# Deformable convolution and token layer on one core: where the running sum lies, and when the next image is prepared

**Profile.** One profiled execution on the slowest core, in us unless ns is written; L12 is line 12 of the kernel. 1 busy time (PEld: TensorE's weight loads), 2 busy tenths in 40 slices (PEclk: granted clock), 3 DMA queues, 4 the chain that ended last, 5 costly groups with the idle time before them and its releaser, 6 DMA issues.

```text
span 4269.5 us, 69598 instructions
## 1 busy us (share of the span) xinstructions
PE 3340.9 (78%) x21394; PEld 2548.5 (60%) x21394; DVE 2927.1 (69%) x7370; ACT 1742.0 (41%) x3521; POOL 2378.1 (56%) x1974
## 2 busy tenths in 40 slices
PE   5879877887779887877577769998988888886751
PEld 2655656566555666666355547776777666775540
DVE  3967878677876887887477777666777777752222
ACT  2544544444444554454223224444444444432320
POOL 2776778777886787876233343334344544433234
PEclk9999999999999999999787779999999999988985
DMA  6988998899889999897311124444555555456754
GB/s 234 355 321 317 371 360 320 313 354 379 334 295 338 357 355 348 345 357 299 101 50 50 50 78 139 141 140 135 162 164 162 172 167 169 149 179 203 213 175 141
DMA packets 454643, 991.94 MB, mean 232 GB/s; under 512 B 76340, under 2 KB 253940, under 8 KB 453128
## 3 DMA queue, kind: packets, MB, share of 16 engines
q0 software_dynamic: 192000, 675.39, 42.9%
q1 hardware_dynamic: 262280, 312.11, 23.1%
HBM read 825.79 MB, written 161.52 MB: 231 GB/s over the span
## 4 chain that ended last, share of the span: by engine, by line
PE 18%; DVE 12%; issue 8%; POOL 6%; ACT 3%; DMA 3%; SPq 2%; DVEq 0%; ACTq 0%; POOLq 0%
PE py L1680 4%; PE ph L1671 3%; DMA w<-in_w 2%; PE fa L1723 2%; POOL slots L1102 2%; PE ga L1827 2%; POOL got L1144 2%; DVE prob L1503 1%; PE ga L1814 1%; DVE ln_stats L1433 1%; PE fa L1705 1%; DVE top L1502 1%; DVE prob L1500 1%; PE pt L1654 1%; POOL ln_rs L1114 1%
## 5 line engine op out<-in xcount | busy, mean ns | idle before, releaser
L320 POOL DMA_INDIRECT rows<-table,idx_all x1152 | 1484.9, 1289 | 499.1 <-issue 271.8
L489 DVE SCALAR_TENSOR_TENSOR mixed_sb<-rows,wts_all,mixed_sb 128x256 f32<-128x256 f32 x3456 | 1405.2, 480 | 406.1 <-ACT mixed_sb L348 399.8
L651 PE MATMUL ps_conv<-sampled,weights 128*128 128x256 f32 x4608 | 1132.9, 390 | 1.9 <-ACT conv_sb L364 1.3
L651 PEld LDWEIGHTS ps_conv<-sampled,weights 128*128 128x128 f32 x4608 | 860.0, 197 | 105.1 <-issue 5.2
L348 ACT ACTIVATE mixed_sb<-rows,wts_all 128x256 f32<-128x256 f32 x1152 | 553.3, 504 | 528.7 <-DMA rows<-table,idx_all 518.8
L638 PE MATMUL ps_turn<-ident,mixed_sb 128*128 128x128 f32 x2304 | 388.8, 293 | 357.5 <-DVE mixed_sb L489 356.7
L638 PEld LDWEIGHTS ps_turn<-ident,mixed_sb 128*128 128x128 f32 x2304 | 259.2, 146 | 571.9 <-DVE mixed_sb L489 553.0
L1114 POOL TENSOR_TENSOR ln_rs<-ln_var,c_power 128x4 f32<-128x4 f32 x64 | 65.8, 1029 | 773.6 <-DVE ln_var L1439 773.1
L1144 POOL DMA_INDIRECT got<-results,cidx x256 | 254.1, 992 | 323.9 <-DVE cidx L1585 226.0
L1322 DVE TENSOR_TENSOR ys<-py,b 128x256 f32<-128x256 f32 x288 | 121.9, 423 | 434.8 <-PE py L1680 396.5
L1680 PE MATMUL py<-w,hid_t 128*128 x1152 | 318.8, 401 | 46.4 <-DVE ys L1322 38.8
(11 more groups left out here) (188 smaller groups left out, 4402.9 us busy)
## 6 DMA issues: line engine op xcount, KB each, us to landing
w<-in_w SPq DMA_DIRECT2D x288, 256.0 KB
xs<-slots SPq DMA_DIRECT2D x288, 128.0 KB
results<-ys SPq DMA_DIRECT2D x288, 128.0 KB, 3.0
table<-tok SPq DMA_DIRECT2D x68, 512.0 KB, 8.5
rows<-table,idx_all POOLq DMA_INDIRECT x1152, 6.7
raw<-in_x SPq DMA_DIRECT2D x8, 2048.0 KB, 15.4
conv_raw<-conv_sb SPq DMA_DIRECT2D x32, 512.0 KB, 7.6
firsts<-first SPq DMA_DIRECT2D x32, 512.0 KB, 2.7
```

The costliest lines, as they stand in the source:

```text
L320: pool.indirect_dma_start(rows[:, g % RING, :], None, tables[b], bass.IndirectOffsetOnAxis(idx_all[:, par, r, j, q, t:t + 1], 0))\
L489: ins = dve.scalar_tensor_tensor(mixed_sb[:, g % (2 * MIX), :], rows[:, g % RING, corner * C:(corner + 1) * C], wts_all[:, par, r, j, q, t ...
L651: last = pe.matmul(ps_conv[:, m, 0:STEP], weights[:, t, h, m * P:(m + 1) * P], sampled[:, pair % FILES, h, :], start=(t == 0 and h == 0), ...
```

**Timings so far.**

| what | before |
|---|---|
| median of 3 runs | 4255.32 us (4238.94 to 4256.56) |
| the profiled execution | 4271.39 us, span 4269.5 us |
| PE, PEld busy | 3340.9 us (78%), 2548.5 us (60%) |
| DVE, ACT, POOL busy | 2927.1 us (69%), 1742.0 us (41%), 2378.1 us (56%) |
| DMA | 991.94 MB, mean 232 GB/s |

**Reference program.**

```python
off = conv3x3(x, w_off, b_off).reshape(B, K, 2, H, W)     # K = 9 taps
py = hh + ky + off[:, :, 0]; px = ww + kx + off[:, :, 1]
sampled = corner(y0, x0, wy0 * wx0) + corner(y0, x1, wy0 * wx1) \
        + corner(y1, x0, wy1 * wx0) + corner(y1, x1, wy1 * wx1)
out = jnp.einsum('bckhw,ock->bohw', sampled, wk)
out = relu(out * inv + (beta - mu * inv))                 # batch statistics
```

**Patch.** ScalarE's first corner and VectorE's running sum go to two banks of PSUM (four tiles, two pairs); only the last corner is written to SBUF for TensorE. VectorE waits for both sides' scaling, ScalarE for the mixing of two pairs earlier. The turned pairs have two banks instead of three. The product uses two banks, by turns of the step, and its copy comes at pair 4 instead of pair 2. The positions' bank is gone; the offsets' bank serves for it. The preparing of the next image is laid out in slots: statistics of the third and fourth image in the last three steps of the image before, offsets and table over steps 1 to 12 (5 to 12 for the second image) instead of steps 6 to 14, and ScalarE's copies of them two or three pairs after TensorE's work.

```diff
-    FIRST_TURN = 6
+    ACCS = 2
+    TURNS = 2
+    LAST_SLOT = 13 * TAPS
...
-        ps_turn = ps("ps_turn", [P, MIX, CHUNK])
-        ps_conv = ps("ps_conv", [P, HALVES, CHUNK])
+        ps_turn = ps("ps_turn", [P, TURNS, CHUNK])
+        ps_acc = ps("ps_acc", [P, 2 * ACCS, C])
+        ps_conv = ps("ps_conv", [P, 2, HALVES, STEP])
         ps_tok = ps("ps_tok", [P, CHUNK])
         ps_off = ps("ps_off", [P, CHUNK])
-        ps_pos = ps("ps_pos", [P, CHUNK])
...
+        def stats_step(m):
+            return 1 if m == 1 else (m - 1) * IMG_STEPS - 3
+        def norm_step(m):
+            return stats_step(m) + 3
+        def slot(m, k, total):
+            first = (norm_step(m) % IMG_STEPS + 1) * TAPS
+            return (m - 1) * IMG_STEPS * TAPS + first + k * (LAST_SLOT - first) // total
+        def duo_slot(m, n):
+            return slot(m, n, DUOS)
+        def offset_slot(m, r, i):
+            return slot(m, r * (2 * TAPS + 6) + i, ROUNDS * (2 * TAPS + 6))
+        def turn_slot(m, r):
+            return slot(m, r * (2 * TAPS + 6) + 2 * TAPS, ROUNDS * (2 * TAPS + 6))
+        def group_slot(m, g):
+            return duo_slot(m, g * GROUP + GROUP - 1) + 4
...
-                if st == 0 and b + 1 < B:
-                    load_image(b + 1)
+                for m in range(1, B):
+                    if s == (0 if m == 1 else norm_step(m - 1)):
+                        load_image(m)
                 if s >= 2 and s % 2 == 0:
                     store_conv(s // 2 - 1)
-                if b + 1 < B and st > FIRST_TURN:
-                    for g in range(2 * (st - FIRST_TURN - 1), min(2 * (st - FIRST_TURN), GROUPS)):
-                        write_group(b + 1, g)
-                if b + 1 < B and st == IMG_STEPS - 1:
-                    for g in range(2 * (IMG_STEPS - 1 - FIRST_TURN), GROUPS):
-                        write_group(b + 1, g)
+                if b + 1 < B:
+                    for g in range(GROUPS):
+                        if s == group_slot(b + 1, g) // TAPS:
+                            write_group(b + 1, g)
...
-                    if st == 4 and n == 7 and b + 1 < B:
-                        inverse_root(b + 1)
+                    for m in range(1, B):
+                        if s == norm_step(m) and n == 3:
+                            inverse_root(m)
...
-                    if pair >= MIX:
-                        act.wait_ge(turned, pair - MIX + 1)
+                    if pair >= ACCS:
+                        act.wait_ge(mixed, 2 * (pair - ACCS) + 2)
                     par, r, j, q, t = weight(s, side, n)
-                    act.activation(mixed_sb[:, g % (2 * MIX), :], rows[:, g % RING, 0:C], ACT.Copy,
+                    act.activation(ps_acc[:, g % (2 * ACCS), :], rows[:, g % RING, 0:C], ACT.Copy,
...
-                               ps_turn[:, pair % MIX, :], ACT.Copy).then_inc(filed, 1)
+                               ps_turn[:, pair % TURNS, :], ACT.Copy).then_inc(filed, 1)
...
-                               ps_conv[:, :, 0:STEP], ACT.Copy).then_inc(conv_kept, 1)
+                               ps_conv[:, half, :, :], ACT.Copy).then_inc(conv_kept, 1)
...
-                    if s >= 1 and n == LAG:
+                    if s >= 1 and n == 2 * LAG:
                         conv_copy(s - 1)
                     if b + 1 < B:
-                        if n == 1 and st in (8, 10):
-                            keep_offsets(b + 1, st // 2 - 4)
-                        duo = (st - FIRST_TURN) * 4 + n // 2 - 1
-                        if n % 2 == 0 and n > 0 and 0 <= duo < DUOS:
-                            keep_duo(b + 1, duo)
+                        for r in range(ROUNDS):
+                            if pair == turn_slot(b + 1, r) + LAG:
+                                keep_offsets(b + 1, r)
+                        for duo in range(DUOS):
+                            if pair == duo_slot(b + 1, duo) + LAG + 1:
+                                keep_duo(b + 1, duo)
...
-                            dve.wait_ge(scaled, g + 1)
+                            dve.wait_ge(scaled, g + 2 - side)
                         else:
                             dve.wait_ge(mix_order, s * (4 * TAPS) + 4 * n + 2 * (corner - 2) + side + 1)
                         par, r, j, q, t = weight(s, side, n)
+                        if corner == CORNERS - 1 and s * TAPS + n >= MIX:
+                            dve.wait_ge(turned, s * TAPS + n - MIX + 1)
                         ins = dve.scalar_tensor_tensor(
-                            mixed_sb[:, g % (2 * MIX), :], rows[:, g % RING, corner * C:(corner + 1) * C],
-                            wts_all[:, par, r, j, q, t, corner:corner + 1], mixed_sb[:, g % (2 * MIX), :],
+                            mixed_sb[:, g % (2 * MIX), :] if corner == CORNERS - 1 else ps_acc[:, g % (2 * ACCS), :],
+                            rows[:, g % RING, corner * C:(corner + 1) * C],
+                            wts_all[:, par, r, j, q, t, corner:corner + 1],
+                            ps_acc[:, g % (2 * ACCS), :],
                             ALU.mult, ALU.add)
                         if corner < CORNERS - 1:
...
+            def ahead(pair):
+                s, n = pair // TAPS, pair % TAPS
+                for m in range(1, B):
+                    first = stats_step(m)
+                    if s in (first, first + 1) and n > 0:
+                        take_stats(m, s - first, n - 1)
+                    if s == first + 2 and n == 0:
+                        gather_stats(m)
+                    if s == first + 2 and n == 2:
+                        group_means(m)
+                    if s == first + 2 and n == 5:
+                        group_vars(m)
+                    if s == norm_step(m) and n in (4, 7):
+                        normalize(m, n // 7)
+                    for r in range(ROUNDS):
+                        at = pair - turn_slot(m, r)
+                        if at == 4:
+                            take_positions(m, r)
+                        if at == 5:
+                            split_positions(m, r)
+                        if at == 6:
+                            floor_positions(m, r)
+                        if at == 8:
+                            fractions(m, r)
+                        if at == 10:
+                            entries(m, r)
+                        if at in (12, 14, 16, 18):
+                            corner_weights(m, r, (at - 12) // 2)
...
-                if r == 0:
-                    pe.wait_ge(var_ready, b + 1)
-                else:
-                    pe.wait_ge(pos_taken, b * ROUNDS + r)
                 for q in range(PXT):
-                    last = pe.matmul(ps_pos[:, q * P:(q + 1) * P], off[:, r, q * P:(q + 1) * P],
+                    last = pe.matmul(ps_off[:, q * P:(q + 1) * P], off[:, r, q * P:(q + 1) * P],
...
-                if pair >= MIX:
-                    pe.wait_ge(filed, pair - MIX + 1)
+                if pair >= TURNS:
...
-                if t == 0 and s >= 1:
-                    pe.wait_ge(conv_kept, s)
+                if t == 0 and s >= 2:
+                    pe.wait_ge(conv_kept, s - 1)
                 for h in range(HALVES):
                     for m in range(HALVES):
-                        last = pe.matmul(ps_conv[:, m, 0:STEP], weights[:, t, h, m * P:(m + 1) * P],
-                                         sampled[:, pair % FILES, h, :], start=(t == 0 and h == 0),
-                                         stop=(t == TAPS - 1 and h == HALVES - 1))
+                        last = pe.matmul(ps_conv[:, s % 2, m, :], weights[:, t, h, m * P:(m + 1) * P],
+                                         sampled[:, pair % FILES, h, :], start=(t == 0 and h == 0 and m == 0),
+                                         stop=(t == TAPS - 1 and h == HALVES - 1 and m == HALVES - 1))
...
+            def ahead(pair):
+                s, n = pair // TAPS, pair % TAPS
+                for m in range(1, B):
+                    if s == stats_step(m) + 2 and n in (1, 4):
+                        average(m, n // 4)
+                    for r in range(ROUNDS):
+                        for i in range(HALVES * TAPS):
+                            if pair == offset_slot(m, r, i):
+                                offsets(m, r, i // TAPS, i % TAPS)
+                        if pair == turn_slot(m, r) + LAG:
+                            turn_offsets(m, r)
+                    for n_duo in range(DUOS):
+                        if pair == duo_slot(m, n_duo):
+                            turn_duo(m, n_duo)
...
```

More of the change, by code:

```diff
@@ L409, in group_means @@
                 dve.wait_ge(grouped, b * 2 + 1)
-                so.mark(dve.tensor_copy(gmean[:, :], ps_pos[:, 0:HALVES]))
+                so.mark(dve.tensor_copy(gmean[:, :], ps_off[:, 0:HALVES]))
                 dve.wait_ge(means_ready, b * 2 + 1)
@@ L420, in group_vars @@
                 dve.wait_ge(grouped, b * 2 + 2)
```

(20 more changed lines are left out.)

**Forecast.** It took GpSimd's gathers and their DMA as pacing the gather part; of GpSimd's 162 us wait for VectorE, 84 us were reachable and 60%, 50 us, taken, plus 0 to 10 us from ScalarE: 4205 us, 8 in 10 between 4145 and 4270.

**Effect.** New time over old: 0.9393, so faster.

The changed kernel takes 3992.11 us (median of 4 runs, 3991.23 to 3992.43) against 4252.18 us for the kernel before (four runs, 4238.94 to 4256.56), a ratio of 0.9393 with a 95% interval of 0.9371 to 0.9415: 260 us less, 6.1%. The prediction was 4205 us with a range of 4145 to 4270, so the direction was right and the size over five times too small.

A forecast was written before the change was run, and what follows sets the result against it.

The forecast's parts named there:

- The pace is set by GpSimd's gathers and the DMA behind them: Gather part: GpSimd's gathers and their DMA set the pace, with VectorE and TensorE close behind.
- TensorE's busy share there (177 of 200 us): Gather part, while preparing: packed preparing pushes TensorE near its limit, 177 of 200 us against 159, so mixing falls behind.
- the bound: Gather part: what can come back is GpSimd's wait for VectorE, 162 us in 257 waits.
- 84 us of it as within reach: GpSimd's 162 us wait for VectorE: 78 us would remain at 0.31 us per gather, 84 us are to be had.
- 50 us as gained: Gather part: 60% of the 84 us comes back, since spreading leaves TensorE's total about as long as the gathers need.
- Nothing touches GpSimd's own 1485 us: Gather part: the change leaves GpSimd's own 1485 us as they were.
- the 163 us for the convolution's bank: ScalarE's wait before the convolution's copies goes, but mostly hides in the ring of twelve rows: 0 to 10 us counted.
- That spreading the preparing returns 50 us by itself: Gather part: spreading TensorE's offset and table work over 12 steps (8 for the second image) gives back 50 us.
- That additions cost the same with PSUM: VectorE's additions of 128x256: 423 ns with an operand in PSUM, 426 ns with both in SBUF, so no cost.
- The rival, 4300 us through slower additions: VectorE idles 0.48 us in every fifth of 576 pairs and PSUM writes slow: near 4300 us; chance of slower 0.14.
- Its 166 us: VectorE's PSUM writes slower by 10% of 480 ns in 3456 operations: 166 us, mostly hidden by slack before the gathers.

**Why the prediction had the direction right and the size wrong.**

The main cause of the 260 us is where ScalarE's copy of each table tile stands in its program. Before the change it came one pair after TensorE had turned the tile, ahead of the next pair's scaling, and waited up to 4.5 us for TensorE's whole pair; so VectorE, TensorE and ScalarE took turns, two pairs in 7.6 us. With that one copy put back in the changed kernel, and all else left, the time rose from 3992 to 4128 us, over half of the gain, and in a stretch with preparing 111 gathers started in 200 us instead of 133. Putting back only ScalarE's copy of the convolution's sums, from pair 4 of a step to pair 2, costs 19 us in the changed kernel, both copies 145 us. The other 110 us or so come with the running sum in PSUM, which alone, with the waits it needs, took the kernel before from 4252 to 4143 us. The shares depend on the order in which they are taken: with the new order already there, the sum's place is worth 46 us, and the later copy of the convolution, 19 us here, took 81 us off the kernel before when made alone.

Point by point:

- "The pace is set by GpSimd's gathers and the DMA behind them" held where no table tiles are made, as in the last image, where GpSimd was busy issuing for 161 of 200 us. In the stretches with preparing the loop over ScalarE's copy set it. The prediction took TensorE's busy share there (177 of 200 us) for its cause; after the change TensorE is busier still (184 us) and 133 gathers start where 115 did.
- The step that failed is the bound: the prediction took GpSimd's wait for VectorE, 162 us, as all that could come back, and counted 84 us of it as within reach and 50 us as gained. That wait is not the size of the loss: it grew from 162 to 341 us while the kernel became 260 us faster. Part of the lost time lay inside the gathers' own instructions, and the loop over ScalarE's copy of the table tiles, worth 136 us in the changed kernel, was no term of the sum.
- "Nothing touches GpSimd's own 1485 us" was wrong: it fell to 1101 us. The mean of 1289 ns hid a 0.94 us instruction with stalls that made single ones last up to 12.3 us. Of the 36 that took 4 us or more, 33 ended 0.80 to 0.83 us after VectorE's unbroken run of additions with two SBUF inputs did. Making both inputs SBUF again in the changed kernel brought 1106 ns and 4044 us; sending all outputs to SBUF left 956 ns and 3988 us (one run each). The 383 us aren't the gain either: with the sum in PSUM alone the issues were 382 us shorter, and the kernel only 110 us faster.
- Of ScalarE's waits the prediction counted the 163 us for the convolution's bank, at 0 to 10 us of time; moving that copy alone, with a second bank for the product, took 81 us off the kernel before. It left out the larger one, 303 us for the table's tiles, which stood in the same view.
- That spreading the preparing returns 50 us by itself isn't borne out: with both copies early and the preparing still spread the kernel took 4137 us, level with the 4143 us of the sum in PSUM with nothing spread. The spreading's use may be that it leaves 2.1 pairs (second image) or 3.2 pairs (third and fourth) between two table tiles instead of 2, so that the tiles' one bank can wait for a late copy. A late copy of the tiles without spreading wasn't tried, so how much of the 136 us needs the spreading stays open.
- That additions cost the same with PSUM was right: 484 and 475 ns against 480. The rival, 4300 us through slower additions, didn't come about. Its 166 us also counted 3456 writes to PSUM where 2304 go there; a tenth of 480 ns on those would be 111 us.

The causes overlap, and the traces suggest that they feed one another: a wait of ScalarE makes VectorE fall behind; VectorE then adds without a break, which stops GpSimd; then no gathered rows are left. Taking away either the wait (the later copy of the convolution's sums alone) or the two SBUF inputs (the sum in PSUM alone) lifts the last image from 128 gathers in 200 us to 154 and 152, at 408 to 409 GB/s. Of the stretches of 200 us, laid end to end through the gather part of every run, none moved more than 411 GB/s, so the DMA engines seem to be the limit there. That would also be why the two together bring no more in the last image, where the changed kernel starts 148 gathers.

**What to carry to other kernels.**

In an engine that works in program order, a copy placed before its source exists delays everything behind it; place it by when the producer is done, and look for loops that pass through three engines. When an instruction's mean is well above its usual length, list its long instances and see what the other engines do until they end, before calling its total a floor. A releaser's total wait bounds nothing by itself.

**What the runs showed of the hardware.**

- An indirect gather's issue on GpSimd takes 0.94 us. While VectorE ran additions of 128x256 with both tensor inputs in SBUF without a gap, single ones lasted up to 12.3 us. With one input in PSUM the mean was 956 ns, wherever the output went.
- In the changed kernel the DMA engines moved 397 to 408 GB/s at a share of 1.01 to 1.03, and the median gather landed 11.8 us after its issue. In the kernel before it was 6.7 us, at 315 to 362 GB/s.
- ScalarE's scaling of 128x256 took 476 ns into PSUM and 504 ns into SBUF; VectorE's additions took 475 to 484 ns with or without PSUM.
